# Squaring and summing a chunk's outputs in two halves of four heads, a slot apart

**Profile.** How to read it: one execution, slowest core, us unless ns; L and a number is a source line. 1 busy time by engine, 2 the same in 40 slices (tenths; PEclk the granted TensorE clock), 3 DMA queues, 4 the chain that set the end, 5 groups by cost and what they waited for, 6 DMA issues and landing times. The chain is left out here.

```text
span 3814.4 us, 87233 instructions
## 1 busy us (share of the span) xinstructions
PE 3285.9 (86%) x32714; PEld 2460.1 (64%) x32714; DVE 2706.4 (71%) x5657; ACT 2059.8 (54%) x4631; POOL 1849.6 (48%) x1711
## 2 busy tenths in 40 slices
PE   4788888888888888968999999986898599989998
PEld 3677777777777777745666566654666366656665
DVE  5577777777777777647777667775999477767775
ACT  3556566566666566523666366632444366636662
POOL 3455555555555555433666266632122466526662
PEclk8699999999999999989999999997999799999999
DMA  4111111111111111023112312222112212131122
GB/s 123 24 24 25 24 25 26 24 25 25 25 25 25 24 25 24 11 86 87 43 46 65 90 43 52 68 70 65 46 49 54 63 46 58 46 97 48 45 72 70
DMA packets 409630, 182.71 MB, mean 48 GB/s; under 512 B 235808, under 2 KB 384384, under 8 KB 406656
## 3 DMA queue, kind: packets, MB, share of 16 engines
q1 hardware_dynamic: 409216, 177.15, 18.9%
HBM read 94.47 MB, written 40.12 MB: 35 GB/s over the span
## 5 line engine op out<-in xcount | busy, mean ns | idle before, releaser
L1192 POOL TENSOR_TENSOR delta_cv<-delta_cv,delta_last_tap 96x256 f32<-96x256 f32 (+1 forms) x448 | 379.3, 847 | 617.7 <-DVE delta_cv L1610 616.3
L1610 DVE SCALAR_TENSOR_TENSOR delta_cv<-delta_ps,delta_conv_qk,delta_cv 96x256 f32<-96x256 f32 x512 | 245.1, 479 | 175.4 <-ACT delta_last_tap L1462 165.0
L1610 DVE SCALAR_TENSOR_TENSOR delta_cv<-delta_ps,delta_conv_v,delta_cv 128x256 f32<-128x256 f32 x384 | 185.1, 482 | 210.4 <-ACT delta_last_tap L1462 202.2
L1919 POOL TENSOR_TENSOR g_a_rn<-g_a_clip,g_minus_half 128x16 f32<-128x16 f32 x64 | 186.4, 2912 | 271.5 <-DVE g_a_clip L2183 243.3
L1919 POOL TENSOR_TENSOR f_a_rn<-f_a_clip,f_minus_half 128x16 f32<-128x16 f32 x64 | 186.3, 2911 | 260.8 <-DVE f_a_clip L2183 232.5
L2136 ACT ACTIVATE g_a_pr<-g_ps,g_a_nb,g_a_rn 128x128 f32<-128x128 f32 x512 | 185.9, 468 | 146.4 <-DVE g_a_nb L2217 146.4
L2136 ACT ACTIVATE f_a_pr<-f_ps,f_a_nb,f_a_rn 128x128 f32<-128x128 f32 x512 | 185.9, 468 | 146.3 <-DVE f_a_nb L2217 146.3
L1461 ACT ACTIVATE delta_cv<-delta_ps,delta_conv_qk 96x256 f32<-96x256 f32 x256 | 121.2, 473 | 243.1 <-PE delta_ps L1294 242.0
L1238 PE MATMUL delta_ps<-delta_state,delta_qk 96*128 96x192 f32 x1024 | 201.3, 341 | 27.7 <-DVE delta_kd L1560 27.1
L1238 PEld LDWEIGHTS delta_ps<-delta_state,delta_qk 96*128 96x128 f32 x1024 | 170.1, 195 | 42.8 <-issue 39.7
L1477 ACT ACTIVATE delta_vt<-delta_cv 128x256 f32<-128x256 f32 x192 | 79.9, 416 | 195.1 <-POOL delta_cv L1192 195.1
(11 more groups left out here) (347 smaller groups left out, 10233.5 us busy)
## 6 DMA issues: line engine op xcount, KB each, us to landing
f_a_vm<-f_a_v SPq DMA_DIRECT2D x128, 130.0 KB, 2.3
g_a_vm<-g_a_v SPq DMA_DIRECT2D x128, 130.0 KB, 2.3
delta_gd<-delta_dram_row SPq DMA_DIRECT2D x16, 1024.0 KB, 4.6
window_vm<-window_v SPq DMA_DIRECT2D x64, 128.0 KB, 2.3
f_m_x<-y SPq DMA_DIRECT2D x24, 256.0 KB, 3.5
delta_dram_inv<-delta_sub SPq DMA_DIRECT2D x16, 256.0 KB, 2.1
f_m_more<-x SPq DMA_DIRECT2D x16, 256.0 KB, 4.4
x<-f_m_x SPq DMA_DIRECT2D x16, 256.0 KB, 2.3
```

The lines of the kernel that those rows point to most:

```text
L1192: pool.tensor_tensor(cv[0:M, t % 3], cv[0:M, t % 3], last_tap[0:M, t % 3], ALU.add).then_inc(summed.sem, 1)
L1610: dve.scalar_tensor_tensor(out=cv[0:M, t % 3], in0=ps[0:M, conv_bank(t), j:j + U], scalar=wts[:, j:j + 1], in1=cv[0:M, t % 3], op0=ALU.mul ...
L1919: pool.tensor_tensor(rn[:, u % 2], clip[:, u % 2], minus_half[:], ALU.pow).then_inc(rn_sb.sem, 1)
```

**Old kernel.**

| | value |
|---|---|
| median of 3 runs | 3817.16 us (3813.29 to 3824.3) |
| profiled execution | 3816.13 us, span 3814.4 us |
| mean granted TensorE clock | 0.949 |
| delta stage, 200 to 1640 us: PE busy | 1271.98 us of 1440 |
| delta stage: DVE busy | 1051.25 us |
| delta stage: ACT busy | 869.59 us |
| delta stage: POOL busy | 783.35 us |

**Computes.**

```python
q = _l2norm(silu_conv(h @ Wq)) * scale        # (B, T, 8, 96), T = 1024, B = 4
k = _l2norm(silu_conv(h @ Wk))
v = silu_conv(h @ Wv)                         # (B, T, 8, 192)
def step(S, inp):
    S = S * jnp.exp(g_t)[..., None, None]
    delta = (v_t - jnp.einsum('bhk,bhkv->bhv', k_t, S)) * b_t[..., None]
    S = S + jnp.einsum('bhk,bhv->bhkv', k_t, delta)
    return S, jnp.einsum('bhk,bhkv->bhv', q_t, S)
_, o = jax.lax.scan(step, S0, xs)
o = o * jax.lax.rsqrt(jnp.mean(o * o, axis=-1, keepdims=True) + EPS) * onorm_w
x = x + (o * jax.nn.silu(h @ Wg)).reshape(B, T, H * dv) @ Wo
```

**Modification.** The square and its sum are each issued twice, for four heads at a time. ScalarE's first half goes to slot 10 and its second to slot 11; each waits only for its own half of the outputs and of the state's update. VectorE's first half goes to slot 11, its second to slot 12, ahead of the small operation that adds epsilon. The marks count two steps and three steps per chunk, and the ScalarE copy that overwrites `vr` waits for both sums.

```diff
-    osq_sb = mark("osq_sb")
-    ostat_step = mark("ostat_step", 2)
+    osq_sb = mark("osq_sb", 2)
+    ostat_step = mark("ostat_step", 3)
...
-                if i == 0:
-                    C = chunk(t, 11)
-                    if C is not None:
-                        o_sb.need(act, C)
-                        up_ps.need(act, C)
-                        act.activation(vr[:, C % 3], o[:, C % 2], ACT.Square).then_inc(osq_sb.sem, 1)
+                C = chunk(t, 10 + i)
+                if C is not None:
+                    o_sb.need(act, C, i + 1)
+                    up_ps.need(act, C, i + 1)
+                    mine = slice(HB * i, HB * i + HB)
+                    act.activation(vr[:, C % 3, mine], o[:, C % 2, mine], ACT.Square).then_inc(osq_sb.sem, 1)
...
-                            ostat_step.need(act, C - 3, 1)
+                            ostat_step.need(act, C - 3, 2)
...
+                for i in range(2):
+                    C = chunk(t, 11 + i)
+                    if C is not None:
+                        osq_sb.need(dve, C, i + 1)
+                        mine = slice(HB * i, HB * i + HB)
+                        dve.tensor_reduce(ostat[:, 0, mine], vr[:, C % 3, mine], AX.X, ALU.add).then_inc(ostat_step.sem, 1)
                 C = chunk(t, 12)
                 if C is not None:
-                    osq_sb.need(dve, C)
                     of_sb.need(dve, C - 1)
-                    dve.tensor_reduce(ostat[:, 0, :], vr[:, C % 3], AX.X, ALU.add).then_inc(ostat_step.sem, 1)
-                    ostat_step.need(dve, C, 1)
+                    ostat_step.need(dve, C, 2)
```

**Effect.** Run time stayed within half a per cent, down by 0.44%.

The changed kernel took 3802.3 us (median of 5 runs, 3798.51 to 3808.36) against 3821.14 us before (5 runs, 3813.29 to 3824.3): ratio 0.9956, 95% interval 0.994 to 0.9971. It is faster by 0.44%, between 0.29 and 0.6%. The profiled execution took 3798.51 us, its span is 3796.7 us, 17.7 us less than before, and its mean granted clock 0.956.

A forecast was written before the change was run, and what follows sets the result against it. TensorE, busiest in the first stage's recurrence, was taken to wait for VectorE's delta_kd; 16 odd chunks at 0.55 and 16 even at 0.25 make 13 us, about 12 off 3817 after give-back: 3805 us, between 3788 and 3822.

The forecast's parts named there:

- ScalarE's square, halved and moved, in the odd chunk: Slots 10 and 11: first half hides in ScalarE's idle time; the odd chunk's next products start 0.5 to 0.6 us earlier.
- The sum: Even chunk, VectorE: 0.94 us put into slot 11, 0.8 us gained in slot 12; 0.2 to 0.3 us won.
- The fixed cost: Cutting each operation in two costs a fixed part; VectorE does 0.14 us more per chunk.
- The way to the other side: Slot 11's half sum delays slot 12's taps, GpSimd, ScalarE, TensorE by 0.4 us per chunk: 3830 us; slower chance 0.12.

**Why the prediction was right, and where it was wrong.**

The forecast was 3805 us, 12 us less, in a range of 3788 to 3822; the kernel took 3802.3, 18.8 us less (ratio 0.9956, 0.994 to 0.9971).

A unit below is two chunks, and its undisturbed length is the one that recurs from unit to unit in a trace; there are 15 in the stretch read.

**The main cause: ScalarE's square, halved and moved, in the odd chunk.** The forecast said that the first half would hide in ScalarE's idle time of slot 10, so that slot 11 loses 0.7 us and the transposed copy, for which TensorE stood 0.81 us, comes earlier; net 0.5 to 0.6 us. The wait fell from 0.81 to 0.17 us, and the next products with the state came 0.70 us earlier within the unit. With the square alone cut and moved, and VectorE's sum untouched, the kernel took 3799.3 us, ratio 0.9956 (0.9941 to 0.9971), as fast as with both, and its undisturbed unit fell from 94.18 to 93.53 us, 0.65 of the 0.77 us that the whole change brought. This step was right.

**The sum: the step that failed.** The forecast started from TensorE's wait for VectorE's `kd`, 27.1 us ahead of the next chunk's products, and counted 0.2 to 0.3 us in the even chunk because the sum directly ahead of `kd` shrinks by 0.8 us. By its own numbers the half put into the slot before adds 0.94 us to a VectorE with little idle time there, so the term should have been 0.14 us the other way; the positive sign had no reason. With the sum alone cut and moved that wait fell to 19.7 us, and the unit only from 94.18 to 94.08. Two things happened that it did not have.

- The 0.5 us by which the even chunk's products started earlier did not come from the sum's length, as VectorE does 0.13 us more in two halves. It came from a multiplication of 16 elements a lane that stands ahead of the sum. Before, VectorE stood idle for 0.14 us until GpSimd's power had its operand ready, and the multiplication then took 0.69 us beside GpSimd's addition. With the half sum ahead of it, it started without a pause (0.08 us before the recorded end of the instruction ahead of it) at the end of the addition, and took 0.27 us: 0.22 and 0.42 us won, 0.13 lost. In a kernel with most of GpSimd's solve left out, where another addition stands at that place, it took 0.74 us with the halved sum, and TensorE's wait was back at 1.58 us; in the two chunks of that kernel where it took 0.17 us, the wait was 1.0 us.
- And 0.45 us of it was taken back within the next 2.6 us. TensorE's following transposes wait for ScalarE's SiLU, and that for GpSimd's addition, which started 3.62 us after the one before it in both kernels, held by the diagonal solve. That GpSimd sets this stretch is shown by the kernel with 11 of its 14 solve steps left out: TensorE's waits ahead of the gate's products fell from 62.8 to 3.5 us and the unit to 89.30 us, part of it as these units hold no time at half clock. With the halved sum too, one of its units had the multiplication pass unhindered, and the 0.58 us won was still there in the unit's last products (88.62 us against 89.22). With the full solve the even chunk kept about 0.05 us.

**The fixed cost** was forecast at 0.14 us a chunk on VectorE; it was 0.13 (2 x 0.940 less 1.752). ScalarE's was 0.20 (2 x 0.841 less 1.483). With both cut and neither moved, the unit was 0.22 us longer and the kernel took 3817.45 us, ratio 1.0007 (0.9998 to 1.0017). The Trainium skill, page "VectorE: DVE Perf Modes", section on the TRN2 errata, gives a ScalarE instruction between SBUF operands a fixed 224 cycles at 1.2 GHz, an estimate of 0.19 us, and the trace agrees with 0.20.

**The way to the other side** was that the half sum delays the taps of slot 12 and with them GpSimd and ScalarE by 0.4 us a chunk, for 3830 us. In the even chunk the taps did come later, 0.86 us measured against TensorE's output projection (0.42 us before its start, then 0.44 us after), but GpSimd was behind with its power and solve steps and did not wait for them; its addition stood 1.25 us after that start before and 1.23 us after. In the odd chunk the 0.64 us that ScalarE had gained made up for it: the taps stood 7.35 us behind the first product of slot 11's inversion before and 7.40 us after.

**The sum of the terms and the clock.** Forecast were 0.8 us a unit; measured 0.77. The 12 us of the forecast are therefore the schedule's, and the terms inside were off in opposite ways (odd 0.70 for 0.55, even 0.05 for 0.25). What lies between 12 and 18.8 us was not in the forecast. Part of it is the spread of the runs: measured again, the changed kernel took 3802.23 us against 3816.12 (21 runs of the kernel before), 13.9 us less. The rest, in the traces, goes with the clock, a term that the forecast left out. TensorE was granted 0.50 of full speed, the 1.2 GHz level, for 122.9 us between 200 and 1600 us against 143.4 before. Nearly every unit has one such stretch of 6.8 us, which is in the undisturbed length: it comes in the even chunk, in the instance read after TensorE had been busy for only 3.94 of 6.80 us. Some units have a second one of 10.2 us, which makes the unit 3.7 to 3.8 us longer in the kernel before, and 4.7 in the changed one. It starts in the inversion of the odd chunk, after TensorE had been busy for 5.38 of 6.80 us with products that were largely 32x32. The windows of the kernel before show such a pair of stretches, before the fall and in it:

```profile
438.50:445.30 6.80, 5.38 (x113) 4.57 (x114) 6.62 (x14) 4.15 (x12) 1.98 (x2) 1.00 0.01 2
445.30:455.50 10.20, 10.20 (x93) 9.06 (x86) 9.01 (x16) 6.88 (x16) 5.20 (x5) 0.50 0.01 2
```

In the profiled executions there were three of the second kind before, one in the changed kernel, one with the square alone halved, four with the sum alone halved. That last kernel came out slower, ratio 1.0015 (1.0005 to 1.0025), on a schedule that is 0.10 us a unit shorter. Why one length of the unit meets more of them than another is not settled. A second trace of the changed kernel had 133.1 us at half clock, so part of it varies between executions. The interval of the result, 11 to 23 us, also holds the schedule's part alone. The Trainium skill, page "TensorE: Matmul & The Clock Gate", section "Part 1: The HAM clock gate", calls the clock's activity window free-running, so that the same kernel can meet it at another phase. The two traces of one kernel differ as that would have it; the phase itself no trace here shows.

**What to carry to other kernels.**

A wait with a large total is worth only what the next wait behind it lets through: here 7.4 us came off the wait for `kd` in 15 units and 0.10 us off the unit, while a wait of 9 us in total gave 0.65 us a unit, since no later wait took it back. In a periodic kernel, take the recurring length of the period from the trace as well as the time; it resolved 0.03 us where the runs spread by 10 us, and it tells schedule from clock when the periods compared hold the same time at half clock. Cutting a long operation in two paid here where one half went into its own engine's idle time, ahead of an operation that TensorE waited for; cut and left in place, square and sum cost 0.22 us a unit. A short operation can matter too: one of 0.17 us took 0.69 us beside GpSimd's addition, and moving it won more than cutting the sum cost.

**What the runs showed of the hardware.**

A multiplication of two operands of 16 elements a lane on VectorE took 0.69 us in all 16 units of the kernel before, when it started 0.07 us after an addition of GpSimd, and ended with it (67.73 against 67.70). At the end of the addition, where it met a solve step of GpSimd of 0.26 us, it took 0.27 us and ended 0.03 us after that step. In two units of the kernel with the sum alone halved it took 0.16 us there, and the solve step, started 0.01 us ahead of it, took 0.31 us. The Trainium skill, page "SBUF — State Buffer", section "Who interferes with whom", says that a VectorE instruction with two inputs in SBUF contends with a GpSimd instruction that reads SBUF, and the section "SBUF: two separate sides" that whichever starts first gets the shared pair of ports for its whole length. For the addition the trace agrees. Beside GpSimd's power (L1201) it does not. The kernel before:

```profile
1059.18 1.64 POOL L1201 TENSOR_TENSOR delta_rn<-delta_n,delta_minus_half 128x8 f32<-128x8 f32 x1
...
1059.37 0.17 DVE L1662 SCALAR_TENSOR_TENSOR delta_npb<-delta_brk,delta_ex 128x16 f32<-128x16 f32 x1
```

L1662 also has two inputs in SBUF, started 0.19 us into a power of 1.64 us, and took 0.17 us there, as in all 16 units (168 to 171 ns). What is held is therefore not the reported length of every GpSimd instruction; why the power lets it pass was not tried.
